# Delta recurrence with four chunk-record buffers and a loop of four chunks

### What does this kernel compute?

```python
CS = 32
n = Lq // CS                      # 1024 / 32 = 32 chunks
...
A = jnp.where(strict_lo, kb @ jnp.swapaxes(k, -1, -2), 0.0)
Tinv = jax.scipy.linalg.solve_triangular(eye + A, ..., lower=True, unit_diagonal=True)
u = Tinv @ v
w = Tinv @ kb
def step(S, xs):
    q_i, k_i, u_i, w_i = xs
    attn = jnp.where(strict_up, 0.0, q_i @ jnp.swapaxes(k_i, -1, -2))
    u_i = u_i - w_i @ S
    o_i = q_i @ S + attn @ u_i
    S = S + jnp.swapaxes(k_i, -1, -2) @ u_i
    return (S, o_i)
_, out = jax.lax.scan(step, S0, (mv(q), mv(k), mv(u), mv(w)))
```

### Which lines change?

The record buffers become four, each with a semaphore of its own, and a load waits for the chunk four back. Body and loop are four chunks long on every engine: the straight-line body does chunks 0 to 3 and the loop runs seven times. The output buffer `osum` stays at two. The arithmetic and the order of the work within a chunk are those of before.

```diff
-        inp = sb("scan_in", [D, 2, B, REC])
+        inp = sb("scan_in", [D, AHEAD, B, REC])          # AHEAD = 4
...
-        STEPS = NC_ // 2
+        STEPS = NC_ // AHEAD
...
-        def pairs(eng, body):
+        def rounds(eng, body):
 
             body(0)
             with eng.Fori(1, STEPS) as i:
                 body(i)
...
         def _(sp):
             def body(i):
-                for e in range(2):
-                    n = 2 * i + e
+                for e in range(AHEAD):
+                    n = AHEAD * i + e
                     if not is_first(i):
                         for g in range(2):
-                            sp.wait_ge(s_mk[g], n - 1)
-                            sp.wait_ge(s_resid[g], n - 1)
+                            sp.wait_ge(s_mk[g], n - (AHEAD - 1))
+                            sp.wait_ge(s_resid[g], n - (AHEAD - 1))
                     sp.dma_start(inp[:, e, :, :], recs[bass.ds(n, 1), :, :].rearrange("n p (b c) -> (n p) b c", c=REC)
                                  ).then_inc(s_in[e], 16)
...
         def _(pe):
             def body(i):
-                for e in range(2):
-                    n = 2 * i + e
+                for e in range(AHEAD):
+                    n = AHEAD * i + e
                     start = is_first(i) and e == 0
                     pe.wait_ge(s_in[e], 16 * (i + 1))
...
         def _(dve):
-                        if not is_first(i):
-                            dve.wait_ge(s_out[e], 16 * i)
-                        nc.vector.tensor_tensor(osum[:, e, seqs[g], :], qpart[:, seqs[g], :], p_k[g][:, :, CS:2 * CS],
+                        if not is_first(i) or e >= 2:
+                            dve.wait_ge(s_out[e % 2], 16 * (AHEAD // 2 * i + e // 2))
+                        nc.vector.tensor_tensor(osum[:, e % 2, seqs[g], :], qpart[:, seqs[g], :], p_k[g][:, :, CS:2 * CS],
                                                 ALU.add).then_inc(s_osum[g], 1)
```

More of the change, by code:

```diff
@@ L1042, in delta_scan @@
     recs = scratch["records"]
+    AHEAD = 4
     with ExitStack() as ctx:
         sb, ps, sem = alloc(nc, ctx)
-        inp = sb("scan_in", [D, 2, B, REC])
+        inp = sb("scan_in", [D, AHEAD, B, REC])
         sflip, rflip, uflip = (sb(n, [D, B, DH]) for n in ("sflip", "rflip", "uflip"))
@@ L1051, in delta_scan @@
         p_k = [ps(f"p_k{g}", [D, HALF_B, 2 * CS]) for g in range(2)]
-        s_turn, s_zero, s_in, s_out = sem("d_turn"), sem("d_zero"), [sem("d_in0"), sem("d_in1")], [sem("d_out0"), sem("d_out1")]
+        s_turn, s_zero, s_in, s_out = sem("d_turn"), sem("d_zero"), [sem(f"d_in{e}") for e in range(AHEAD)], [sem("d_out0"), sem("d_out1")]
         s_ms, s_resid, s_rflip, s_mu, s_uflip, s_mk, s_state, s_sflip, s_qpart, s_osum = (
@@ L1069, in body @@
             def body(i):
-                for e in range(2):
-                    n = 2 * i + e
+                for e in range(AHEAD):
+                    n = AHEAD * i + e
                     if not is_first(i):
                         for g in range(2):
-                            sp.wait_ge(s_mk[g], n - 1)
-                            sp.wait_ge(s_resid[g], n - 1)
+                            sp.wait_ge(s_mk[g], n - (AHEAD - 1))
+                            sp.wait_ge(s_resid[g], n - (AHEAD - 1))
                     sp.dma_start(inp[:, e, :, :], recs[bass.ds(n, 1), :, :].rearrange("n p (b c) -> (n p) b c", c=REC)
                                  ).then_inc(s_in[e], 16)
-            pairs(sp, body)
+            rounds(sp, body)
         @block.gpsimd
@@ L1091, in body @@
                     pool.dma_start(O[:, bass.ds(n * CS * B, CS * B)],
-                                   osum[:, e, :, :].rearrange("p b c -> p (b c)")).then_inc(s_out[e], 16)
-            pairs(pool, body)
+                                   osum[:, e % 2, :, :].rearrange("p b c -> p (b c)")).then_inc(s_out[e % 2], 16)
+            rounds(pool, body)
             for e in range(2):
-                pool.wait_ge(s_out[e], 16 * STEPS)
+                pool.wait_ge(s_out[e], 16 * (NC_ // 2))
         @block.tensor
@@ L1140, in body @@
                         mm.then_inc(s_mk[g], 1)
-            pairs(pe, body)
+            rounds(pe, body)
         @block.scalar
@@ L1154, in body @@
                         nc.scalar.copy(qpart[:, seqs[g], :], p_s[g][:, :, CS:2 * CS]).then_inc(s_qpart[g], 1)
-            pairs(act, body)
+            rounds(act, body)
         @block.vector
@@ L1187, in body @@
                         dve.wait_ge(s_qpart[g], n + 1)
-                        if not is_first(i):
-                            dve.wait_ge(s_out[e], 16 * i)
-                        nc.vector.tensor_tensor(osum[:, e, seqs[g], :], qpart[:, seqs[g], :], p_k[g][:, :, CS:2 * CS],
+                        if not is_first(i) or e >= 2:
+                            dve.wait_ge(s_out[e % 2], 16 * (AHEAD // 2 * i + e // 2))
+                        nc.vector.tensor_tensor(osum[:, e % 2, seqs[g], :], qpart[:, seqs[g], :], p_k[g][:, :, CS:2 * CS],
                                                 ALU.add).then_inc(s_osum[g], 1)
-            pairs(dve, body)
+            rounds(dve, body)
 def gate_mix(nc, X, V, L, O, w):
```

### What did one profiled run look like?

The page is one execution under the profiler, slowest core; times in us unless marked ns, Lnnn a source line. Parts: engine busy times, 40 slices in busy tenths (PEclk is TensorE's granted clock), DMA queues, the critical chain, the costliest instruction groups (busy, mean ns, idle before and its releaser), DMA issues. The chain is left out here.

```text
span 2694.5 us, 40524 instructions
## 1 busy us (share of the span) xinstructions
PE 2118.2 (79%) x14215; PEld 1113.7 (41%) x14232; DVE 1441.3 (53%) x2402; ACT 799.7 (30%) x1243; POOL 655.3 (24%) x418
## 2 busy tenths in 40 slices
PE   4887777699999999958999999447689873889910
PEld 1333222244444444414444444136465543568810
DVE  4888989501111110033699999957555435534434
ACT  4555555322222222242323222001123351212213
POOL 4888888400000000010000000001022300620055
PEclk7999998899999999979999999759888875899965
DMA  5555555300000000002033322236511020159932
GB/s 203 186 177 181 191 189 190 128 0 0 0 0 0 0 0 0 0 27 65 15 99 99 76 70 70 63 111 211 146 17 23 9 95 17 48 164 282 287 84 78
DMA packets 230408, 242.69 MB, mean 90 GB/s; under 512 B 113519, under 2 KB 182320, under 8 KB 230192
## 3 DMA queue, kind: packets, MB, share of 16 engines
q1 hardware_dynamic: 210210, 222.56, 27.4%
q0 software_dynamic: 5632, 12.59, 1.4%
q10 hardware_dynamic: 14478, 6.50, 0.8%
HBM read 177.64 MB, written 51.38 MB: 85 GB/s over the span
## 5 line engine op out<-in xcount | busy, mean ns | idle before, releaser
L408 POOL TENSOR_TENSOR read<-state,crow 128x1024 f32<-128x1024 f32 x128 | 300.6, 2352 | 69.7 <-DVE state L446 69.6
L691 DVE SCALAR_TENSOR_TENSOR X<-p_out,scales,X 128x512 f32 (+1 forms) x16 | 12.0, 750 | 492.6 <-PE p_out L637 492.6
L210 PE MATMUL p_y<-read,centre 128*128 128x512 f32 x512 | 250.7, 607 | 2.3 <-DVE inject L431 1.0
L812 PE MATMUL p_fir<-vs,diag 128*128 128x512 f32 x480 | 217.1, 611 | 44.4 <-DVE acc L1019 44.4
L629 PE MATMUL p_hid<-act,h 128*128 128x512 f32 x512 | 221.6, 594 | 7.5 <-DVE act L685 7.5
L629 PE MATMUL p_hid<-gate,h 128*128 128x512 f32 x512 | 221.0, 593 | 0.0
L321 ACT ACTIVATE decay<-dt,negA 128x512 f32<-128x512 f32 x256 | 175.3, 687 | 143.3 <-DVE state L446 143.0
L827 PE MATMUL p_zc<-X,wconv 128*128 (+1 forms) x384 | 168.4, 598 | 19.7 <-DVE wconv L947 19.4
L921 POOL MEMSET vs<- 128x64 f32 x1 | 0.2, 151 | 685.0 <-POOLq L475 685.0
L446 DVE TENSOR_TENSOR_SCAN state<-decay,state,inject 128x512 f32<-128x512 f32 x128 | 163.3, 1276 | 5.8
L812 PEld LDWEIGHTS p_fir<-vs,diag 128*128 128x128 f32 x480 | 93.2, 196 | 166.3 <-issue 116.8
(11 more groups left out here) (252 smaller groups left out, 3456.5 us busy)
## 6 DMA issues: line engine op xcount, KB each, us to landing
crow<-row_scratch SPq DMA_DIRECT2D x128, 512.0 KB, 3.8
wts<-in_experts SPq DMA_DIRECT2D x96, 384.0 KB, 4.2
scan_in<-record_scratch SPq DMA_DIRECT2D x32, 768.0 KB, 4.3
brow<-row_scratch SPq DMA_DIRECT2D x40, 512.0 KB, 5.0
record_scratch<-rec SPq DMA_DIRECT2D x8, 2560.0 KB, 11.8
slot_scratch<-zeros SPq DMA_DIRECT2D x12, 512.0 KB, 4.9
xin<-slot_scratch SPq DMA_DIRECT2D x96, 64.0 KB, 4.1
result_scratch<-ys ACTq DMA_DIRECT2D x96, 64.0 KB, 3.9
```

Source lines behind the costliest of these rows:

```text
L210: mm = nc.tensor.matmul(p_y[:, h, :], centre[:, :], read[:, k % READS, half[h]], start=False, stop=(n == NSTATE - 1))
L408: nc.gpsimd.tensor_tensor(read[:, k % READS, :], state[:, k % STATES, :], crow[:, k % CROWS, :], ALU.mult).then_inc(s_read, 1)
L812: mm = nc.tensor.matmul(p_fir[:, h, :], diag[:, j, :], vs[:, e, lo:lo + T], start=(j == 0), stop=(j == PE_TAPS - 1))
```

### How fast was the old version?

| what | value |
|---|---|
| median of three runs | 2701.24 us |
| profiled execution's own time | 2696.36 us |
| its span in the profile | 2694.5 us |
| mean granted TensorE clock | 0.893 |
| busy: PE / DVE / ACT / POOL | 79% / 53% / 30% / 24% |
| first to last chunk's first matmul in `delta_scan` | 1778.6 to 1922.8 us |
| TensorE in 1774 to 1928 us | 112.21 us busy, granted clock 0.90, DMA share 0.55, 191 GB/s |
| granted clock at 1774, 1784, 1794, 1804, 1814 us (10 us each) | 0.50, 0.67, 0.50, 0.76, 1.00 |

### What was predicted before the run?

The steady recurrence was taken as bounded by the TensorE-VectorE chain plus record waits, its start by instruction halts. First-time chunks add 13.2 us, later ones give back 5.5: net about +7 us, 2707 us, range 2698 to 2716.

### Faster or slower?

The kernel needs nearly the same time, 0.28% more.

Over ten runs of each kernel the median went from 2698.76 to 2706.45 us; the ratio is 1.0028, with a 95% interval of 1.0018 to 1.0037 (4.9 to 10.0 us). The changed kernel's runs lie between 2701.95 and 2711.18 us. Its profiled execution took 2703.48 us, with a span of 2701.6 us and a mean granted clock of 0.889.

What follows compares the result with a forecast made beforehand.

Steps and rivals of the forecast that it cites:

- The direction: Whole kernel: slower by over 0.2% given 0.54, within 0.2% 0.36, faster by over 0.2% 0.10.
- The reason: Recurrence start, chunks 0 to 3: TensorE halts on issue some 125 matmuls apart, read as waiting for new instructions.
- first-time code: Recurrence, chunks 4 to 7 become first-time code: four chunks at 7.59 in place of 4.28 us add 13.2 us.
- later chunks: Recurrence, 24 later chunks without the record wait: 4.05 in place of 4.28 us each, giving back 5.5 us.
- The net of the two: Recurrence: 13.2 us added and 5.5 us given back, about +7 us, less a little where the last block runs free.
- stay at hand from pass to pass: Recurrence loop, 768 matmuls: code stays between passes; if not, about 2785 us, chance one in fifteen.
- The strongest rival in the forecast: Recurrence start: shorter halts with more loads ahead, added first-time chunks 1 us more each, about 2699 us; no separate chance.
- the halts, not the lower clock, set the pace: Recurrence start: granted clock also near its lower level, but halts set the 7.59 us a chunk.

Runs made afterwards that it cites:

- the two kernels that came out faster: Without the straight-line body, against the kernel before: four buffers and a four-chunk loop, ratio 0.998; two buffers and a two-chunk loop, ratio 0.9987.

### Why was the prediction right, and where its terms were off?

The main cause of the outcome: the change doubled the code that TensorE runs for the first time in the recurrence, from four chunks to eight, and such a chunk takes 6.7 us where a repeated one takes 4.1, because TensorE halts until the next block of 16 KB of instructions (some 125 matmuls with their weight loads) is there. From chunk 0 to chunk 9 the stage took 8.2 us longer, more than the four buffers gave back (3.5 us over the 22 chunks behind it). With the unrolling alone, on two buffers, that first part took 7.3 us longer and the kernel 1.0035 times the time of before; with the four buffers but no second copy of the body it was 0.998 times that time.

- The direction was right and the time was in the range: 2707 us was forecast, 2706.45 us measured. That they agree within 1 us is partly luck: the forecast counts some 6 us up from 2701.24 us, the median of the first three runs, while over ten runs the kernel before took 2698.76 us and the change added 7.7 us. The reason was right: halts on issue in code that runs for the first time, taken as missing instructions. The trace bears it out: six more instruction packets in the stage (6 before, 12 after), and every halt ends 1.3 to 1.6 us behind the end of one.
- The forecast put first-time code at 7.59 us a chunk in place of 4.28, +13.2 us for four chunks: too large. Chunks 4 to 7 took 6.71 us each. The 7.59 came from four blocks of before, 4.92 us each; the ten blocks of the changed kernel came every 4.43 us, one of them without a halt. The chunks that became first-time code had taken 4.48 us each before (4.71, 4.66, 3.92 and 4.62), not the later average of 4.28. Four chunks so cost 8.93 us more; with 0.95 us less in chunks 0 to 3 and 0.19 us more in chunk 8, the sum to chunk 9 is 8.17 us.
- It put later chunks at 4.05 in place of 4.28 us, 5.5 us back for 24 of them: too large as well. They went from 4.26 to 4.10 us, 3.5 us for 22 chunks. The others take 4.04 to 4.13 us, but the first of each pass takes 4.20 or 4.21 us (from 1853.29 to 1857.50 us in the trace), as VectorE begins its subtraction 1.01 us after TensorE's first matmul there, against 0.71 us in the chunk before.
- The net of the two was forecast at some 7 us; in the profiled executions the stage grew by 4.75 us. The two terms were too large by about 5 and 2 us, and being of opposite sign they partly cancelled. That the medians moved by 7.7 us, as forecast, owes something to chance: the profiled executions differ by 7.1 us, of which 3.84 us lie ahead of the stage, in code that the change doesn't touch, and −1.49 us behind it. The same later start, 1782 us in place of 1778.6, is in the profiles of the two kernels that came out faster, so it does not explain the loss. The stage's 4.75 us is just below the measured 4.9 to 10.0 us; where the rest of the medians' move lies is not shown.
- The loop of four chunks was expected to stay at hand from pass to pass, on the evidence of a loop with 752 matmuls in the stage before. It did: no instruction packet came from 1846 to 1930 us. The Trainium skill has, in "Runtime: NRT & Kernel Launch", section "Instruction fetch mechanics", that a taken branch out of a window of two pages waits for a fetch. By that alone each jump back over some six blocks (768 matmuls, 125 to a block) would have halted TensorE; the trace shows no such halt. Six blocks do fit in the 2048 instructions, eight blocks, that the same section of the Trainium skill gives TensorE.
- The strongest rival in the forecast, shorter halts once more loads are ahead, so that added first-time chunks cost only 1 us more each (2699 us), did not happen: they cost 2.2 us more each.
- The forecast said that the halts, not the lower clock, set the pace. The runs bear this out within bounds. A chunk whose code is at hand takes 5.06 us at the lower level (0.50), as chunk 0 of the changed kernel and chunk 2 of the two-chunk loop without a second copy show, and 4.05 us at the upper one. So the lower clock by itself makes at most some 1.0 us of the 2.66 us by which a first-time chunk (6.71 us) is longer; the rest, 1.65 us, comes with the halts. The halts grew by 5.1 us (7.02 to 12.16 us), and the granted clock stayed near its lower level some 30 us longer. What first-time code would cost at the upper level stays open, as no run held the clock up throughout the halts.

### What carries over to other kernels?

Unrolling had a price here that is paid once per copy of the code, 6.7 us in place of 4.1 for a chunk of 192 matmuls: count the instructions that run for the first time and look in the timeline for halts on issue at even distances, before more buffers are paid for with a longer body. A loop that needs its first pass peeled off runs its body for the first time twice; starting the semaphores' counts at a positive value lets the loop do the first pass itself, and here that, with the four buffers, took 0.2% off the kernel before. Buffers and unrolling that come in one change are to be costed apart.

### What did the hardware show that was not expected?

- The next block of instructions isn't there in time although its transfer takes only about 1 us: blocks came every 4.4 to 4.9 us, and TensorE did 125 of these small matmuls, with their weight loads, in less: chunk 0, which had its code at hand, did 192 in 5.06 us at the lower clock, so 125 in 3.3 us. In the trace's records of both kernels the packet behind a halt begins only 1.4 to 3.3 us after that halt has ended, so the blocks came one at a time and not several ahead; why the next one is not asked for sooner, no run shows.
- The granted clock stays down while TensorE halts every few microseconds. In the changed kernel the clock was 0.50 to 0.67 in every stretch of ten microseconds from 1774 to 1834 us, and 1.00 from 1844 us, after the last halt at 1834.32 us. In the two kernels without a second copy the last halt ends at 1808.51 and 1794.35 us, and the clock is at 1.00 in the stretches from 1814 and 1804 us. No run shows what the clock would do without the halts from the start.
- The loop of two chunks without its straight-line body takes 4.34 us for a later chunk, against 4.26 us with it, with the same buffers and nearly the same waits for records in the stage (13.4 us in 20 against 13.6 us in 21). The runs do not show why.
